# Graph layer on one core: superblocks of 48 groups, one more gathered batch, and another order of the last node tiles

### What does this kernel compute?

```python
# x (6250, 128), src and dst (106250,) with dst sorted, edge_attr (106250, 128), W (128, 384), b (128,)
h = jnp.maximum(_layernorm(x, axis=-1), 0.0)
agg_src = segment_sum(h[src], dst, num_segments=6250)
agg_edge = segment_sum(edge_attr, dst, num_segments=6250)
z = jnp.concatenate([h, agg_src, agg_edge], axis=1) @ W.T + b
return x + jax.nn.relu(z)
```

### Which lines change?

44 batches are counted and 25 gathered, in place of 45 and 24. There are 804 groups in place of 824 and superblocks of 48 groups in place of 46, so 17 superblocks (the last of 36 groups) in place of 18 (the last of 42). The node tiles 28 to 31 are finished as two parts, 28 and 29, and 30 and 31; only the last part depends on the last superblock. For that part the products with h and with the edge sums, and the bias as a product with a row of ones, are issued right after the products of the last superblock, and the product with the source sums follows when these are added.

```diff
-    SBG = 46
+    SBG = 48
-    GROUPS = 824
+    GROUPS = 804
-    COUNT_BATCHES = 45
+    COUNT_BATCHES = 44
+    LAST_TILE = (NSB - 1) * SBN // P
     QUADS = [(q, min(q + 4, TILES)) for q in range(0, TILES, 4)]
+    QUADS = [part for q0, q1 in QUADS for part in ([(q0, LAST_TILE), (LAST_TILE, q1)] if q0 < LAST_TILE < q1 else [(q0, q1)])]
...
+    AHEAD = max(SUM_AT)
...
         def final_bank(n):
-            return cnt[0] if FIRST_LATE <= n < NQ and n % 2 else made
+            return [cnt[0], made, cnt[1]][n - FIRST_LATE] if FIRST_LATE <= n < NQ else made
...
                 o = final_bank(n)[:, 0:(q1 - q0) * P]
-                o3 = o.rearrange("p (t f) -> p t f", f=P)
-                nc.vector.tensor_tensor(o3, o3, b_all[:, :].unsqueeze(1).broadcast_to([P, q1 - q0, P]), ALU.add).then_inc(s_ft, 1)
-                dve.wait_ge(s_ft, n + 1)
+                if n != NQ - 1:
+                    o3 = o.rearrange("p (t f) -> p t f", f=P)
+                    nc.vector.tensor_tensor(o3, o3, b_all[:, :].unsqueeze(1).broadcast_to([P, q1 - q0, P]), ALU.add).then_inc(s_ft, 1)
+                    dve.wait_ge(s_ft, n + (n < NQ))
                 dve.wait_ge(done, count)
...
-                    nc.tensor.matmul(o, hx[:, t, :], wT[:, 0, :], start=True, stop=False)
-                    nc.tensor.matmul(o, agg[:, 1, t * P:(t + 1) * P], wT[:, 1, :], start=False, stop=False)
-                    last = nc.tensor.matmul(o, agg[:, 0, t * P:(t + 1) * P], wT[:, 2, :], start=False, stop=True)
+                    if n != NQ - 1:
+                        nc.tensor.matmul(o, hx[:, t, :], wT[:, 0, :], start=True, stop=False)
+                        nc.tensor.matmul(o, agg[:, 0, t * P:(t + 1) * P], wT[:, 2, :], start=False, stop=False)
+                    last = nc.tensor.matmul(o, agg[:, 1, t * P:(t + 1) * P], wT[:, 1, :], start=False, stop=(n != NQ - 1 or t == q1 - 1))
                 last.then_inc(s_fp, 1)
+
+            def last_products_ahead():
+                n = NQ - 1
+                q0, q1 = QUADS[FINALS[n]]
+                pe.wait_ge(s_b, 16)
+                pe.wait_ge(s_cntc, PAIRS)
+                pe.wait_ge(s_add, needed_edges(FINALS[n]))
+                nc.tensor.matmul(final_bank(n)[:, 0:(q1 - q0) * P].rearrange("p (t f) -> p t f", f=P), ones[0:1, 0:1].broadcast_to([1, P]),
+                                 b_all[0:1, :].unsqueeze(1).broadcast_to([1, q1 - q0, P]), start=True, stop=False)
+                for t in range(q0, q1):
+                    o = final_bank(n)[:, (t - q0) * P:(t - q0 + 1) * P]
+                    nc.tensor.matmul(o, hx[:, t, :], wT[:, 0, :], start=False, stop=False)
+                    nc.tensor.matmul(o, agg[:, 0, t * P:(t + 1) * P], wT[:, 2, :], start=False, stop=False)
...
+                if t == AHEAD:
+                    last_products_ahead()
```

More of the change, by code:

```diff
@@ L137, in needed, with needed_edges @@
         return max(n + [SUM_ADD[s] for s in range(NSB) if s * SBN < n1 and min((s + 1) * SBN, GROUPS * GN) > n0])
+    def needed_edges(q):
+        n0, n1 = QUADS[q][0] * P, min(QUADS[q][1] * P, nodes)
+        return max(ITEM_ADD[NUMBER[(kind, i)]] for kind, i in ITEMS if kind == "e"
+                   and LOW_STEP * i - LOW_BACK < n1 and HIGH_STEP * i + LOW_BACK + W2 > n0)
     FINAL_AT = {}
@@ L152, in build @@
     TICKS = max(max(FINAL_AT) + 2, max(ITEM_AT) + 3)
+    AHEAD = max(SUM_AT)
+    assert FINALS[NQ - 1] == QUADS.index((LAST_TILE, LAST_TILE // 4 * 4 + 4)) and XL <= 3
+    assert ADD_TICK[needed_edges(FINALS[NQ - 1])] < AHEAD
     ctx = ExitStack()
@@ L437, in load_x @@
                 if q1 < TILES:
-                    sp.dma_start(to, node_tiles(x, q0, q1)).then_inc(done, 16)
+                    sp.dma_start(to[:, 0:q1 - q0, :], node_tiles(x, q0, q1)).then_inc(done, 16)
                 else:
@@ L446, in store @@
                 if q1 < TILES:
-                    sp.dma_start(node_tiles(out, q0, q1), of).then_inc(done, 16)
+                    sp.dma_start(node_tiles(out, q0, q1), of[:, 0:q1 - q0, :]).then_inc(done, 16)
                 else:
```

### What did one profiled run look like?

The page is one execution under the profiler, slowest core; times in us unless marked ns, Lnnn a source line. Parts: engine busy times, 40 slices in busy tenths (PEclk is TensorE's granted clock), DMA queues, the critical chain, the costliest instruction groups (busy, mean ns, idle before and its releaser), DMA issues.

```text
span 494.8 us, 14192 instructions
## 1 busy us (share of the span) xinstructions
PE 428.0 (86%) x5460; PEld 362.8 (73%) x5460; DVE 354.6 (72%) x943; ACT 307.0 (62%) x599; POOL 334.7 (68%) x328
## 2 busy tenths in 40 slices
PE   1001767999999999999999999999999999999995
PEld 1001644788887888988887888887798988888894
DVE  6795696787867687778777677868777668767513
ACT  9868574666765676576566456667656556765600
POOL 2537787777777777777777777877777777773000
PEclk9999985899999999999999999999999999999999
DMA  9865314665767667767666766657676766754021
GB/s 234 213 201 161 100 38 118 209 200 176 228 196 221 174 208 218 219 192 222 204 202 191 228 188 201 234 177 231 190 220 180 221 213 190 234 177 132 3 68 51
DMA packets 74146, 89.84 MB, mean 182 GB/s; under 512 B 7502, under 2 KB 69007, under 8 KB 74077
## 3 DMA queue, kind: packets, MB, share of 16 engines
q1 hardware_dynamic: 63741, 68.47, 45.4%
q0 software_dynamic: 10336, 20.42, 14.7%
HBM read 82.45 MB, written 6.40 MB: 180 GB/s over the span
## 4 chain that ended last, share of the span: by engine, by line
PE 79%; ACT 9%; DVE 9%; issue 2%; ACTq 0%; DVEq 0%
PE bank L1124 34%; PE bank L1157 19%; PE bank L1086 11%; PE bank L1114 5%; ACT hx L579 3%; PE bank L1142 2%; PE bank L1144 2%; PE bank L1143 2%; ACT agg L569 2%; PE bank L1101 2%; DVE hot L899 2%; ACT counts L646 2%; DVE stats L719 1%; ACT h L587 1%; PE bank L1046 0%
## 5 line engine op out<-in xcount | busy, mean ns | idle before, releaser
L519 POOL DMA_INDIRECT gathered<-h_dram,idx x288 | 302.4, 1050 | 88.0 <-issue 87.7
L646 ACT CAST counts<-bank 128x490 f16<-128x490 f32 x412 | 233.8, 572 | 91.8 <-PE bank L1157 64.6
L1124 PE MATMUL bank<-counts,h 128*128 128x230 f16 (+1 forms) x1764 | 229.4, 261 | 0.0
L1124 PEld LDWEIGHTS bank<-counts,h 128*128 128x128 f16 x1764 | 169.9, 97 | 11.7
L1157 PE MATMUL bank<-hot 128*128 128x245 f16 x824 | 160.9, 278 | 10.6 <-DVE hot L899 4.2
L899 DVE TENSOR_TENSOR hot<-key,iota_key 128x980 f16<-128x980 f16 x206 | 137.2, 666 | 31.5 <-PE bank L1157 29.3
L1157 PEld LDWEIGHTS bank<-hot 128*128 128x128 f16 x824 | 73.1, 102 | 37.6 <-issue 19.6
L899 DVE TENSOR_TENSOR hot<-lane,iota_lane 128x512 f16<-128x512 f16 x206 | 86.4, 419 | 0.0
L885 DVE TENSOR_TENSOR agg<-agg,bank 128x104 f32 x95 | 24.7, 260 | 62.4 <-PE bank L1114 48.2
L635 ACT COPY part<-bank 128x128 f32<-128x128 f32 (+1 forms) x95 | 25.2, 265 | 65.6 <-PE bank L1086 47.4
L1086 PE MATMUL bank<-edge_rows,onehot 128*32 128x128 f32 x1662 | 62.0, 282 | 0.3 <-ACT hx L595 0.3
(11 more groups left out here) (135 smaller groups left out, 274.2 us busy)
## 6 DMA issues: line engine op xcount, KB each, us to landing
edge_rows<-in_edge_attr SPq DMA_DIRECT2D x69, 768.0 KB
gathered<-h_dram,idx POOLq DMA_INDIRECT x288
hx<-in_x SPq DMA_DIRECT2D x6, 448.0 KB, 6.9
h_dram<-h SPq DMA_DIRECT2D x6, 448.0 KB
x_ring<-in_x SPq DMA_DIRECT2D x10, 256.0 KB, 5.1
result<-x_ring SPq DMA_DIRECT2D x10, 256.0 KB, 2.5
counts<-in_x SPq DMA_DIRECT2D x2, 256.0 KB, 4.3
result<-counts SPq DMA_DIRECT2D x2, 256.0 KB
```

Source lines behind the costliest of these rows:

```text
L519: pool.indirect_dma_start(out=dest, out_offset=None, in_=table, in_offset=bass.IndirectOffsetOnAxis(ap=index, axis=0)).then_inc(done, 16)
L646: nc.scalar.copy(counts[s % 2][:, :, 2 * GN * n:2 * GN * (n + 1)], cnt[t % 2][:, 0:2 * KEYW].rearrange("p (n a) -> p a n", a=TILES)).then_ ...
L1124: last = nc.tensor.matmul(sums[s % 2][:, 0:SB_SIZE[s] * GN], h16[:, n // 2, n % 2, :], counts[s % 2][:, n // 2, 0:SB_SIZE[s] * GN], start= ...
```

### What were the times without the change?

| | before |
|---|---|
| device time, median of 3 runs | 496.74 us (495.36 to 496.87) |
| profiled execution: device time, and its span | 496.61 us, 494.8 us |
| busy: PE, DVE, POOL, ACT | 428.0, 354.6, 334.7, 307.0 us |
| share of the chain that ended last | PE 79%, ACT 9%, DVE 9%, issue 2% |
| of that chain: products of superblocks (L1124) | 34% |
| group counts (L1157) | 19% |
| edge sums (L1086) | 11% |
| granted TensorE clock, mean | 0.981 |

### What was predicted before the run?

From 84 us TensorE hardly waits, so its instructions' sum and the short chain behind the last set the end. TensorE 5.3 us less and the end 1.3 less give 6.6, about 490.1; with a 0.5 us wait allowed, 490.4 us (487.9 to 493.2).

### What happened to the run time?

The kernel now needs 1.1% more time.

The changed kernel takes 501.66 us (501.18 to 502.17, 4 runs); the kernel before took 496.62 us in the runs beside it. The ratio is 1.0107, with a 95% interval of 1.0085 to 1.0129: about 5 us slower, where 6.3 us faster was forecast. The profiled execution took 501.2 us, with a span of 499.4 us.

What follows compares the result with a forecast made beforehand.

Steps and rivals of the forecast that it cites:

- TensorE's work shrinks by 5.3 us: On TensorE: fewer superblock columns and group counts, less one more gathered batch and the bias product, leave 5.3 us less.
- 0.43 ns a column: Superblock products on TensorE: cost per column, from 0.49 us for five products of 230; 9,800 columns fewer save 4.2 us.
- the 0.3 us for 98 products: Superblock products on TensorE: 98 fixed shares of about 3 ns, raising the saving from 4.2 to some 4.5 us.
- the bias product: On TensorE: the bias done as a product adds about 0.4 us.
- The slack of some 19 us is nearly gone, and I allow a wait of about 0.5 us: Last gathered batch: lands at 463.8 us, TensorE wants it at about 464.5, so a wait of about 0.5 us.
- The pace of 1.354 us a gather: GpSimd's gathers keep coming 1.354 us apart; twelve more add 16.2 us, the last batch's starting at about 458.9 us.
- The strongest way to the other side, 500 us: Gathers 1.39 us apart, last batch about 10 us late, TensorE waits, kernel takes 500 us; chance of slower 0.03.
- 1.3 us less: Behind the last product: one VectorE operation on 256 columns, about 0.4 us, and half the store save 1.3 us.

### Why was the prediction wrong?

The forecast was 490.4 us, 6.3 us faster; measured were 501.66 us against 496.62, 5 us slower. The main cause is the one more batch that is gathered in place of counted: GpSimd's stream of gathers became too slow for TensorE. Two facts show it. With that batch alone moved, in an otherwise unchanged kernel, the time was 501.8 us, as slow as with the whole change. With 8 of 12 gathers a batch issued and every product kept, the changed kernel took 494.6 us, 7.0 us less, while the same cut left the kernel before at 496.7 us. The batch is not the whole of it: with 24 batches gathered as before and all the rest of the change, the kernel took 498.6 us against 496.4, with 4.0 us of waits for gathered rows. So the rest of the change, which was forecast to gain, also ran into the stream of gathers.

**TensorE's work shrinks by 5.3 us: the right kind and somewhat too large.** Its busy time fell from 428.0 to 423.1 us, by 4.9; with the gathers cut, in an execution with the mean clock of the one before, it was 424.3 us, 3.7 less. By line the group counts fell from 160.9 to 156.7 us and the superblock products from 229.4 to 222.6, but spans of different lines overlap, so these are no terms of the 4.9. The sum was also a little generous: its 0.43 ns a column, 0.49 us for five products of 230, already holds what a product costs beside its columns, so the 0.3 us for 98 products came in twice; and the bias product took 0.62 us and not 0.4.

**"The slack of some 19 us is nearly gone, and I allow a wait of about 0.5 us": this step failed.** It compared supply and demand at one place, the last batch. Before, the last batch's final gather started 23.8 us ahead of its products, but the fifth's only 7.0 us ahead, and rows are ready 3.5 to 4.6 us after that start: some 3 us were to spare. Both kernels gather without a pause; TensorE came to ask faster, and the rows came somewhat slower. From the third to the 14th batch are 187 ticks of the loop before and 175 after. Before, TensorE took 184.9 us for them, 16.8 us a batch, and GpSimd supplied a batch every 16.1 us (last gathers start at 104.4 and 281.6 us). In the changed kernel, where nothing waits for gathered rows because only 8 of 12 are gathered, TensorE took 174.6 us, 15.9 us a batch; with all twelve GpSimd supplied one every 16.6 us (104.9 and 287.8 us). A reserve that grew by 0.7 us a batch now shrank by as much. It was also smaller from the start: the last gather of the third batch started 4.7 us ahead of its products, 9.1 before, as these come three ticks earlier. Part of that is the clock of the execution and not the change: from 65 to 95 us TensorE was granted 0.83 after and 0.72 before, and the changed kernel with 8 of 12 gathers, at 0.72 too, reached the third batch at 111.4 us, between 109.6 after and 113.5 before. So TensorE waited at the fourth, fifth, sixth and 14th batch, 6.2 us in all. Later TensorE took 16.6 us a batch against 16.2 supplied: no more waits. That late reserve cannot pay back an early wait. Summing the batches later in the loop (tick 30 to 398 in place of 16 to 398) took 501.5 us: the waits, 5.9 us, moved to the 20th and 24th batch.

**The pace of 1.354 us a gather: off by 2%, and it mattered.** With 25 batches the gathers came 1.371 to 1.378 us apart in three kernels, so the last batch's final gather started at 466.3 us and not at 458.9. Its rows are ready at about 470, and 25.2 us pass from its products to the end of the span: by these rows the stream alone holds the span at 495 us, where the kernel before had 494.8. At this pace the change could have gained nothing even without any early wait. What moved the pace stands in the traces. Two places of the timeline after:

```profile
201.06 0.94 POOL L531 DMA_INDIRECT gathered<-h_dram,idx  x1 [0.30 <-issue]
201.26 0.70 DVE L924 TENSOR_TENSOR bank<-bank,b_all 128x512 f32<-128x512 f32 x1 [2.34 <-PE bank L1158]
...
205.08 0.66 DVE L911 TENSOR_TENSOR hot<-key,iota_key 128x980 f16<-128x980 f16 x1
205.18 1.71 POOL L531 DMA_INDIRECT gathered<-h_dram,idx  x1 [0.30 <-issue]
```

The kernel before, the changed one, the one with the batch alone moved, the one with 24 gathered batches and the rest of the change, and the one with its batches summed later gather without a pause worth naming, 1,476 gathers in all. VectorE was idle 0.15 us after the start of 357 of them, and none of these took over 1.0 us; it was at the comparison that builds the one-hot matrix of keys (`hot<-key`) at 476, and 360 of these took longer. What the gathers took beyond 0.945 us each adds up to 30.5 us before and 38.8 us after, and to 44.9 us in the kernel with 24 gathered batches and the rest of the change, where they came 1.403 us apart. So the pace depends on how gathers and VectorE's instructions meet. That VectorE holds them up is the likely reading; no run moved its instructions to show it.

**The strongest way to the other side, 500 us: its number came close, not its path.** It had the gathers 1.39 us apart and the last batch late. They came 1.378 us apart, and TensorE took the last batch 7.9 us after its last gather started, without a wait; it had waited at four batches up to 292 us. The nearness of the number is luck. The forecast itself is also 0.2 us off its own sum: 490.1 and a wait of 0.5 us are 490.6, not 490.4.

**The clock: left out.** The 2.5 us wait at the sixth batch was followed by a granted clock of 0.66 over 5 us, some 1.7 us lost. The same was seen behind a wait of 3.3 us in the kernel with its batches summed later (0.66 over 388 to 393 us) and behind one of 3.2 us in the kernel with 24 gathered batches and the rest of the change (0.66 over 130 to 135 us). The waits of 6.2 us and these 1.7 us are 7.9 us of the one execution, beside the 7.0 us that the cut of the gathers gave back. The Trainium skill, "TensorE: Matmul & The Clock Gate", Part 1, states that the array's clock is gated by how busy it has lately been, between 1.2 and 2.4 GHz. The trace agrees: the clock fell only behind such idle stretches once the loop was under way.

**"1.3 us less" at the end, for one VectorE operation of half the size and a smaller store: wrong, about 0.3 us more.** The timeline of the end after:

```profile
492.20 0.43 DVE L924 TENSOR_TENSOR bank<-bank,b_all 128x256 f32<-128x256 f32 x1 [1.16 <-PE bank L1158]
...
492.67 0.42 DVE L928 SCALAR_TENSOR_TENSOR counts<-bank,counts 128x256 f32<-128x256 f32 x1
493.01 0.33 DVE L903 TENSOR_TENSOR agg<-agg,bank 128x180 f32<-128x180 f32 x1
...
493.45 0.68 PE L1158 MATMUL bank<-wT,agg 128*128 128x128 f32 x4 [0.61 <-DVE counts L928]
...
494.17 0.42 DVE L928 SCALAR_TENSOR_TENSOR counts<-bank,counts 128x256 f32<-128x256 f32 x1 [0.28 <-PE bank L1158]
```

VectorE, in its fixed order, first finishes the part before (0.43 and 0.42 us) and only then adds the last sums (L903), for which TensorE's last product stands waiting 0.61 us. What is saved behind that product, about 1 us of VectorE, is spent in front of it, with the bias product. The store is half as large, but from the last VectorE instruction to the end of the span are 4.8 us, as against 4.6 us before. From the last superblock product to the end the span has 10.9 us, 13.3 before, but 2.7 us of tile products had only moved ahead.

**What stays open.** With the gathers cut, the change gained 2.1 us where the sum had 6.6. The end explains 1.2 us of the gap (forecast 0.9 us less with the bias, measured 0.3 more). Comparing the changed kernel with the cut and the kernel before, at nearly the same mean clock (0.980 and 0.981), TensorE's idle time is 2.0 us longer, from small waits of the placing product (1.2 and 0.8 us) and for one-hot matrices, and its busy time is only 3.7 us shorter. What makes the placing product wait, and the last microsecond or so of the gap, were not tested; single profiles scatter by as much. A wait of 1.1 us of the placing product stands also in the kernel with the one batch alone moved. In that kernel only 2.7 us of the 8.7 us of longer idle time are named as waits for gathered rows, and it was not run with its gathers cut; so that the stream costs 7 us is shown for the whole change, and for the batch alone it is argued from the equal time and from gathers being 29% of the chain that ended last.

### What carries over to other kernels?

Moving work from the engine that sets the time to one that is 68% busy is free only if that engine's stream keeps up at every point, not on average and not at the end: list, for each unit that is handed over, when it is ready and when it is used, and take the smallest difference. Before adding a unit, compare its supply interval with the faster consumption that the very change brings about. And an operation moved off the last chain helps only if the engines that feed the chain have nothing else queued in front of it.

### What did the runs show of the hardware?

- An idle stretch of TensorE can cost more than itself: behind waits of 2.5, 3.2 and 3.3 us the granted clock was 0.66 over 5 us, up to 1.7 us lost each time. Behind one more wait of 2.5 us, at 454 us, it stayed at 1.00.
- One program scatters with the mean granted clock. The kernel before with 8 of 12 gathers took 496.6, 497.0 and 498.1 us at 0.981 to 0.982, and 494.7, 494.9 and 495.7 us at 0.988 to 0.989. In the profiles the difference lies at the start of the loop: from 65 to 95 us the kernel before was granted 0.72 (mean 0.981), and with 8 of 12 gathers 0.83 (mean 0.989).
- The gather stream has no fixed pace. Most gathers took 0.94 us with 0.30 us between them, 1.25 us a step, but some took up to 2.7 us; the mean step of the executions without a pause was 1.354 to 1.403 us. None of 357 gathers over which VectorE was idle 0.15 us after their start took over 1.0 us, and 360 of 476 that met its widest one-hot comparison there did.
